# A fused attention and feed-forward block on one core: paired exponentials, a new table of steps, and six unread products per pair

## The chip, the cores and the metric

The kernel runs on one core of a Trainium2 chip. Its engines take instructions each from a queue of its own, in order: TensorE (PE: matrix products and transposes into PSUM; PEld is its weight load), VectorE (DVE), ScalarE (ACT: functions from tables, copies with scale and bias), GpSimd (POOL) and SyncE (SP, which issues the DMAs). They wait for each other by semaphores. The metric is device time in microseconds, less is better; before the change the median of three runs is 438.81 us (438.49 to 439.48).

## The reference

The input is 16 sequences of 256 tokens with 128 features. Cut to what matters:

```python
mod = silu(c) @ wmod                                  # shifts, scales, gates per sequence
h = layernorm(x) * (1 + ca) + sa
Q, K, V = h @ Wq + bq, h @ Wk + bk, h @ Wv + bv       # 8 heads of 16
qq, kq = Q @ Wc2q + bc2q, K @ Wc2q + bc2q             # 8 amplitudes a head
fid = (qq . kq) / (|qq| |kq|)
qw = fid * (1 + 0.1 * sin(pi * fid))
aw = 0.5 * qw + 0.5 * (Q . K) / 4
attn = softmax(aw) @ V @ Wo + bo
x1 = layernorm(h + attn)
qm = (x1 @ W1 + b1) @ Wm + bm
qe = tanh(qm) * cos(qm * pi / 4)
y = layernorm(x1 + (qe @ Wqo + bqo) @ W2 + b2)
x = x + ga * y
h = layernorm(x) * (1 + cb) + sb
f = butterfly(gelu(butterfly(h @ W_exp + b_exp)))     # two chains of 9 stages
x = x + gb * (f @ W_con + b_con + down_bias)
```

## The kernel before

**Work.** Two sequences make a pair of 512 tokens; there are 8 pairs. One body handles the attention tiles of one pair: 8 tiles of 128x1024 scores (two heads with their two key halves each). Stages k = 0 to 7 make the amplitude part: `cosines` (TensorE, four products of 256 columns), Sine (ScalarE, L1143), and a VectorE pass that forms fid * (10 + sin) into `prob` (L1549). Stages k = 8 to 15 make the dot part: `dots` (TensorE, L881; tile m = k - 8), a VectorE pass that adds them to `prob` (L1553), and Exp in place (ScalarE, L1146). Scores have two PSUM buffers, sines two, so TensorE's stage k + 2 waits for VectorE's stage k. Sine 5 below is the Sine of stage 5, dots 2 those of tile 2.

**Steps.** Between stages each engine runs steps of neighbouring pairs, by a table written out by hand: `PLAN[engine][k]` lists what follows stage k - 1 (entry 0 stands ahead of stage 0), for body n, with the pair as an offset (`A_q+1` belongs to pair n + 1). An engine runs its entry when it gets there, and waits for semaphores inside the step. `FINAL` is the table of the last body and of the tail after it; `SETUP` adds one-time work (products that fold the butterfly weights) to bodies 0 and 1. Bodies 2 to 6 hold every kind of step; body n starts with its Sine 0 at 34.6, 80.6, 129.4, 171.8, 216.9, 261.5, 306.0 and 352.3 for n = 0, 1 and so on.

- A steps, first part of the next pair: A_stats and A_norm (layer norm on VectorE and GpSimd), A_h (transposes, then scale and shift), A_qk (amplitudes), A_n2 (norms, on GpSimd's Newton steps), A_hk, A_lk, A_tk (key amplitudes split in 16-bit parts: copy on ScalarE L1069, rest on VectorE, transposes on TensorE L737, copy out on VectorE) and A_hq, A_lq, A_tq for the queries; A_q, A_q1, A_q2 (queries in three bf16 pieces: each a 128x512 product into chainA and an eviction by ScalarE, L1055; the later two subtract the piece just evicted, with -1 on the diagonal, `neg_eye`); A_k, A_k1, A_k2 the same for keys (L1061); A_v; A_hb (ScalarE alone, L1047).
- H0 to H3: probabilities times values (L905), each from two `prob` tiles; E0 and E1: ScalarE's evictions of two of them (L1077).
- P steps, the rest of attention of the pair before: P_o0, P_o1, P_at, P_u, P_x1, P_qm, P_rr (GpSimd), P_sin and P_tanh (ScalarE), P_qe, P_y (TensorE L789 and L790, statistics on VectorE), P_v, P_x2, P_z.
- T steps, the feed-forward part, two pairs back: T_z, T_f0 to T_f3 (product L821, Gelu by ScalarE L1115), T_out (32 products, L806, then VectorE L1491 and GpSimd L1775).

**Tables of functions.** Sine, Gelu and Exp live in different tables; the compiler puts an ACT_TABLE_LOAD where the next function is not in the loaded one. A one-element Silu (L1132) at the start of each body's Sines selects the table.

**Unread products.** The last body and the tail already hold steps W<n>: n products of 128x512 with `neg_eye` whose result nobody reads (L914).

Of the kernel before, what the change touches and what calls it, by code (L numbers as in the profile page):

```python
# [33 lines left out]
ACT = mybir.ActivationFunctionType  # L34
# [28 lines left out]
RSQRT_SEED = float(0x5F3759DF)  # L63


A_STEPS = ("A_stats", "A_norm", "A_h", "A_hb", "A_qk", "A_n2", "A_hk", "A_lk", "A_tk", "A_hq", "A_lq", "A_tq",
           "A_q", "A_q1", "A_q2", "A_k", "A_k1", "A_k2", "A_v")
FIRST_ORDER = {
    "pe": "w12 modulation weights A_h shared w4 biases A_qk w4 A_q turns A_q1 w4 A_q2 w4 A_tk w4 A_tq w2 p0 A_k w4 A_k1 w2",
# [1 line left out]
    "dve": "A_stats scalars A_qk A_n2 A_lk A_lq A_tk weights A_tq gates",  # L71
    "pool": "A_stats A_norm zeros",
}
HEADS, HALVES = ("H0", "H1", "H2", "H3"), ("E0", "E1")
P_STEPS = ("P_o0", "P_o1", "P_at", "P_u", "P_x1", "P_qm", "P_rr", "P_sin", "P_tanh", "P_qe",
           "P_y", "P_v", "P_x2", "P_z")
# [3 lines left out]


PLAN = {
# [5 lines left out]
}  # L88

FINAL = {  # L90
# [4 lines left out]
}  # L95

SETUP = {
# [54 lines left out]
def build(nc, a, out):  # L152

    ctx = ExitStack()
    with ctx:
# [405 lines left out]
        def _(pe):  # L561
# [124 lines left out]
            def chain_a(step, n, q):  # L686
# [12 lines left out]
                elif step == "A_q":  # L699
                    if first(n):  # L700
                        pe.wait_ge(s["A_qk1"], 1)
                        pe.wait_ge(s["w_ident"], 8)
                    else:
                        pe.wait_ge(s["qf_ready"], n + 1)
                    mm(ca_[:, :], wq_d[:, :], h_F[q][:, :], start=True, stop=True).then_inc(s["A_qmm"], 1)  # L705
                elif step in ("A_q1", "A_q2"):
                    piece = HI if step == "A_q1" else MID
                    pe.wait_ge(s["q_ready"], 3 * n + 1 + piece)
                    mm(ca_[:, :], neg_eye[:, :], q_parts[:, piece, :], start=False, stop=True, skip_group_check=True)\
                        .then_inc(s["A_qmm"], 1)  # L710
                elif step == "A_k":
                    pe.wait_ge(s["q_ready"], 3 * n + 3)
                    pe.wait_ge(s["qf_ready"], n + 1)
                    mm(ca_[:, :], wk_d[:, :], h_F[q][:, :], start=True, stop=True).then_inc(s["A_kmm"], 1)  # L714
                elif step in ("A_k1", "A_k2"):
                    piece = HI if step == "A_k1" else MID
                    pe.wait_ge(s["k_ready"], 3 * n + 1 + piece)
                    mm(ca_[:, :], neg_eye[:, :], k_parts[:, piece, :], start=False, stop=True, skip_group_check=True)\
                        .then_inc(s["A_kmm"], 1)
                elif step == "A_v":  # L720
                    pe.wait_ge(s["k_ready"], 3 * n + 3)
                    if first(n):
                        pe.wait_ge(s["w_v"], 16)
                    for t in range(T):
                        last = mm(ca_[:, P * t:P * t + P], h_F[q][:, P * t:P * t + P], wv[:, :], start=True, stop=True)
                    last.then_inc(s["A_vmm"], 1)
                elif step in ("A_tk", "A_tq"):
                    side = step == "A_tk"
                    if first(n):
                        pe.wait_ge(s["q_ready"], 3)  # L730
                    if not side:
                        pe.wait_ge(s["kf_ready"], n + 1)
                    pe.wait_ge(s["A_lo"], 2 * n + 2 - side)
                    for g in range(2):
                        for t in range(T):
                            at = H * t + 4 * g
                            last = nc.tensor.transpose(ca16[:, TOK * g + P * t:TOK * g + P * t + P],  # L737
                                                       parts[:, side, at:at + 4, :, :].rearrange("p h c q -> p (h c q)"),
                                                       ident16[:, :])
                    last.then_inc(s[step], 1)  # L740
# [266 lines left out]
        def _(act):  # L1007
# [110 lines left out]
            def body(n, q, at, general=False):  # L1118
# [14 lines left out]
                for k in range(2 * TILES):  # L1133
                    m = k % TILES
                    if k < TILES:
# [5 lines left out]
                        need(act, s["tile_read"],  # L1141
                             2 * TILES * n + m - 1 if m >= 2 else 2 * TILES * (n - 1) + m + TILES - 1)
                        fn(sines[:, m % 2, :], score[m % 2][:, :], ACT.Sin, scale=SIN_SCALE).then_inc(s["sin_done"], 1)  # L1143
                    else:
                        act.wait_ge(s["tile_read"], 2 * TILES * n + TILES + m + 1)
                        fn(prob[:, m, :], prob[:, m, :], ACT.Exp, scale=0.05).then_inc(s["exp_done"], 1)  # L1146
                    steps(k + 1)
                    for step in setup("act", n, k):
                        if step[0] == "A":
# [698 lines left out]
```

## Time and profile before

| | |
|---|---|
| median of 3 runs | 438.81 us |
| profiled execution | 439.82 us |
| its span, first to last instruction | 437.2 us |
| mean granted TensorE clock | 0.89 |
| busy: PE, PEld | 358.9 us (82%), 250.5 us (57%) |
| busy: DVE, ACT, POOL | 303.1 us (69%), 293.3 us (67%), 229.0 us (52%) |
| chain that ended last, by engine | PE 39%, POOL 19%, DVE 18%, issue 10%, ACT 9% |

Times in the views count from the first instruction. A busy share says how much of the span an engine worked; the chain says what was waited for last. In a line of the timeline the bracket at the end gives the idle time ahead of the instruction and what ended it; matmuls are pipelined and their ends modelled.

### The profile page before, as it was taken

Reading aid. Unit: us, or ns where it says so; the run is one execution under the profiler, and the core shown is the slowest. Engines: PE = TensorE matmul, PEld = TensorE weight load, DVE = VectorE, ACT = ScalarE, POOL = GpSimd, SP = SyncE. Lnnn points to the kernel's source line nnn. Section 1 sums busy time; section 2 is a strip of 40 time slices with the busy share of each in tenths; the row PEclk is TensorE's granted clock in tenths of the full one; section 3 lists DMA queues with packets and bytes.
Section 4 is the critical chain, followed back from the end, with each engine's and each line's share of the span. In section 5 each row is a group of like instructions: output and inputs, shape, how many; then the busy total and the mean of one; then the engine's idle time right before and its main releaser. Section 6 shows DMA issues by size and latency. Waiting matters only on the chain.

```text
span 437.2 us, 7938 instructions
## 1 busy us (share of the span) xinstructions
PE 358.9 (82%) x2531; PEld 250.5 (57%) x2550; DVE 303.1 (69%) x658; ACT 293.3 (67%) x397; POOL 229.0 (52%) x618
## 2 busy tenths in 40 slices
PE   7788687886888898869886997699859977898973
PEld 6767564685646575547463746374636454464743
DVE  3483899586767688867776877687667765584662
ACT  5033458556888788878787878787878686586320
POOL 7206672579567646853776467745771372261220
PEclk9598889999989599979897989798988896699998
DMA  5419820891052937463738263916492549020000
GB/s 97 127 24 126 125 68 3 111 178 26 1 83 44 116 96 96 62 87 97 90 48 102 84 88 52 112 69 94 56 97 63 94 45 115 0 73 1 25 1 28
DMA packets 45008, 31.78 MB, mean 73 GB/s; under 512 B 11504, under 2 KB 43531, under 8 KB 44972
## 3 DMA queue, kind: packets, MB, share of 16 engines
q1 hardware_dynamic: 44944, 31.34, 45.9%
q8 instruction: 17, 0.28, 0.3%
q14 instruction: 19, 0.16, 0.2%
q10 hardware_dynamic: 28, 0.01, 0.0%
HBM read 10.29 MB, written 2.13 MB: 28 GB/s over the span
## 4 chain that ended last, share of the span: by engine, by line
PE 39%; POOL 19%; DVE 18%; issue 10%; ACT 9%; SPq 1%; DMA 1%; POOLq 1%; DVEq 0%; ACTq 0%
PE chainX L806 6%; PE score L881 5%; DVE prob L1553 5%; PE av L905 3%; DVE prob L1549 3%; PE chainP L790 3%; POOL var L1668 3%; PE av L821 2%; ACT sines L1143 2%; DVE stat L1316 2%; PE chainP L789 2%; PE score L961 1%; PE chainX L821 1%; POOL rn L1696 1%; POOL slope L1692 1%
## 5 line engine op out<-in xcount | busy, mean ns | idle before, releaser
L1549 DVE SCALAR_TENSOR_TENSOR prob<-sines,score 128x1024 f32<-128x1024 f32 x64 | 77.3, 1217 | 27.8 <-ACT sines L1143 27.8
L1143 ACT ACTIVATE sines<-score 128x1024 f32<-128x1024 f32 x64 | 65.6, 1025 | 23.0 <-PE score L862 22.9
L1553 DVE SCALAR_TENSOR_TENSOR prob<-score,prob 128x1024 f32<-128x1024 f32 x64 | 75.5, 1215 | 5.6 <-PE score L881 5.3
L1146 ACT ACTIVATE prob<-prob 128x1024 f32<-128x1024 f32 x64 | 66.2, 1048 | 5.6 <-DVE prob L1553 5.4
L862 PE MATMUL score<-qf,kfpad 128*128 128x256 f16 x256 | 41.6, 288 | 15.0 <-DVE prob L1549 11.7
L881 PE MATMUL score<-qs,ks 128*128 128x256 bf16 x256 | 46.2, 320 | 8.2 <-ACT q_parts L1055 2.6
L881 PEld LDWEIGHTS score<-qs,ks 128*128 128x128 bf16 x256 | 26.4, 111 | 28.0 <-DVE prob L1549 8.0
L862 PEld LDWEIGHTS score<-qf,kfpad 128*128 128x128 f16 x256 | 25.4, 105 | 28.3 <-DVE prob L1549 19.0
L1658 POOL TENSOR_TENSOR agg<-stat 128x4 f32<-128x4 f32 x21 | 4.3, 204 | 64.2 <-DVE stat L1316 64.2
L905 PE MATMUL av<-prob,v_T 128*32 128x256 f32 x512 | 34.4, 407 | 1.1 <-ACT o_F L1077 0.8
L1055 ACT ACTIVATE q_parts<-chainA,cols 128x512 bf16<-128x512 f32 x24 | 16.3, 679 | 28.1 <-PE chainA L705 20.2
L806 PE MATMUL chainX<-wdn,g_F 128*128 128x128 f32 x224 | 26.8, 278 | 1.2 <-ACT g_F L1115 1.2
L806 PEld LDWEIGHTS chainX<-wdn,g_F 128*128 128x128 f32 x224 | 25.8, 193 | 1.5 <-ACT g_F L1115 1.5
L905 PEld LDWEIGHTS av<-prob,v_T 128*32 128x32 f32 x512 | 15.5, 117 | 17.5 <-issue 9.6
L1061 ACT ACTIVATE k_parts<-chainA,cols 128x512 bf16<-128x512 f32 x24 | 16.4, 683 | 10.7 <-PE chainA L714 8.4
L1668 POOL TENSOR_TENSOR var<-var,neg_half 128x4 f32<-128x4 f32 x21 | 21.3, 1014 | 1.6
L821 PE MATMUL chainX<-h_F,wup 128*128 128x512 f32 (+1 forms) x34 | 19.0, 643 | 2.8 <-ACT g_F L1115 2.6
L1316 DVE BATCH_NORM_STATS2 stat<-chainP 128x6 f32<-128x128 f32 x60 | 13.4, 284 | 11.1 <-PE chainP L790 10.2
L737 PE MATMUL chainA<-ident,parts 128*128 128x128 f16 x128 | 13.1, 264 | 7.7 <-DVE parts L1397 7.6
L821 PE MATMUL av<-h_F,wup 128*128 128x512 f32 (+1 forms) x26 | 18.2, 792 | 0.0
L1775 POOL TENSOR_TENSOR o_T<-o_T,x2c 128x512 f32<-128x512 f32 x7 | 8.9, 1270 | 17.1 <-DVE o_T L1491 17.1
L1115 ACT ACTIVATE g_F<-chainX,bup 128x512 f32<-128x512 f32 (+1 forms) x17 | 11.5, 674 | 8.2 <-PE chainX L821 8.1
(335 smaller groups left out, 873.7 us busy)
## 6 DMA issues: line engine op xcount, KB each, us to landing
qs<-q_parts SPq DMA_DIRECT2D x64, 128.0 KB, 4.8
ks<-k_parts SPq DMA_DIRECT2D x64, 128.0 KB, 5.1
rows<-gate_rows SPq DMA_DIRECT2D x8, 512.0 KB, 4.0
x_a<-in_L_attn_x SPq DMA_DIRECT2D x8, 256.0 KB, 5.9
kfpad<-kf SPq DMA_DIRECT2D x32, 64.0 KB, 2.5
x_p<-in_L_attn_x SPq DMA_DIRECT2D x8, 256.0 KB, 5.9
out<-o_T SPq DMA_DIRECT2D x7, 256.0 KB, 2.5
prob<-in_L_wmod SPq DMA_DIRECT2D x1, 384.0 KB, 4.3
```

Source lines behind the costliest of these rows:

```text
L806: last = mm(bank[:, P * t:P * t + P], g_F[:, c, P * t:P * t + P], wdn[:, c, :], start=c == 0, stop=c == CH - 1)
L821: mm(bank_up(h, c, alone)[:, toks(h)], wup[:, P * c:P * c + P], h2_F[:, toks(h)], start=True, stop=True)\
L862: last = mm(score[m % 2][:, 512 * u + S * k:512 * u + S * k + S], kfpad[q][:, h, S * b + P * k:S * b + P * k + P], qf[q][:, h // 4, S * b: ...
L881: last = mm(score[m % 2][:, at:at + S], keys, qs[q][:, h, S * b:S * b + S], start=True, stop=True)
L905: last = mm(av[32 * j:32 * j + 32, S * g:S * g + S], v_T[q][:, 2 * b + k, 4 * g + j, :], prob[:, 2 * w + j // 2, 512 * (j % 2) + S * k:512 ...
L1061: fn(k_parts[:, piece, :], ca_[:, :], ACT.Identity, bias=cols[:, BK_D:BK_D + 1]).then_inc(s["k_ready"], 1)
L1143: fn(sines[:, m % 2, :], score[m % 2][:, :], ACT.Sin, scale=SIN_SCALE).then_inc(s["sin_done"], 1)
L1146: fn(prob[:, m, :], prob[:, m, :], ACT.Exp, scale=0.05).then_inc(s["exp_done"], 1)
L1316: last = v.bn_stats(stat[c][:, t, :], tiles[t])
L1549: v.scalar_tensor_tensor(prob[:, m, :], sines[:, m % 2, :], 10.0, score[m % 2][:, :], ALU.add, ALU.mult).then_inc(s["tile_read"], 1)
L1553: v.scalar_tensor_tensor(prob[:, m, :], score[m % 2][:, :], 2.5, prob[:, m, :], ALU.mult, ALU.add).then_inc(s["tile_read"], 1)
L1668: g.tensor_tensor(spread, spread, neg_half[:, ts], ALU.pow).then_inc(sem(sem_agg, h), 1)
```

## The change

Exp of two neighbouring tiles becomes one instruction of 128x2048, issued at the odd stages behind the VectorE pass of the odd tile. `PLAN` is written anew for all engines but SP; `FINAL` loses A_q2 on TensorE (it now ends in the body before) and gains E0 on ScalarE and P_o1 on GpSimd (both moved from the end of the body before). Three new steps on TensorE, A_w0, A_w1 and A_w2, make three, two and one products of `neg_eye` with the highest query piece into chainA, which nobody reads; they wait for A_qk's eviction by VectorE, long past there, and are left out for pair 0.

```diff
+FILL = {"A_w0": 3, "A_w1": 2, "A_w2": 1}
...
 PLAN = {
-    "pe": ["A_q2+0 H0-1 H1-1 A_k+0", "A_k1+0", "P_o0-1 A_k2+0 H2-1 H3-1 A_v+0 P_o1-1 A_h+1", "P_at-1 T_z-2 A_qk+1", "P_u-1 T_f0-2", "T_f1-2", "T_f2-2 P_x1-1", "P_qm-1", "A_tk+1", "T_f3-2", "A_tq+1 T_out-2", "A_q+1", "P_qe-1 A_q1+1", "", "P_y-1", "", ""],
-    "act": ["A_k1+0", "A_k2+0 E1-1 A_v+0", "A_h+1 P_at-1", "T_z-2", "", "T_f0-2 T_f1-2", "P_x1-1 A_hk+1", "A_hq+1 P_sin-1", "T_f2-2 T_f3-2 P_tanh-1", "A_hb+0", "A_q+1", "P_qe-1", "A_q1+1", "", "A_q2+1", "E0+0 A_k+1", ""],
-    "dve": ["P_o0-1", "P_o1-1", "A_qk+1", "P_u-1 A_n2+1", "", "P_x1-1", "P_qm-1 A_lk+1", "A_tk+1", "A_lq+1", "A_stats+2 A_tq+1", "T_out-2", "", "", "", "P_y-1", "", "P_v-1 P_x2-1"],
-    "pool": ["", "", "A_qk+1", "", "P_u-1 A_n2+1 P_rr-1", "", "", "", "", "", "P_tanh-1", "", "", "A_stats+2 T_out-2", "P_y-1 A_norm+2", "P_x2-1", "P_z-1 P_o1+0"],
+    "pe": ["A_k+0 H0-1 H1-1", "A_k1+0", "A_k2+0 H2-1 P_o0-1 H3-1 A_v+0 P_o1-1 A_h+1", "P_at-1 T_z-2 A_qk+1", "P_u-1", "A_w0+1 T_f0-2 T_f1-2", "", "A_w1+1 P_x1-1 A_w2+1 T_f2-2", "P_qm-1 A_tk+1", "T_f3-2", "A_tq+1 T_out-2", "", "A_q+1 P_qe-1", "A_q1+1", "P_y-1 A_q2+1", "", ""],
+    "act": ["A_k1+0 E0-1 A_k2+0", "E1-1 A_v+0", "A_h+1", "P_at-1 T_z-2", "A_hb+0", "T_f0-2 T_f1-2", "", "P_x1-1 A_hk+1", "A_hq+1 T_f2-2 T_f3-2", "P_sin-1 P_tanh-1", "A_q+1", "P_qe-1 A_q1+1", "A_q2+1", "", "", "A_k+1", ""],
+    "dve": ["P_o0-1", "P_o1-1", "A_qk+1", "P_u-1 A_n2+1", "", "P_x1-1", "", "A_lk+1 P_qm-1", "A_tk+1 A_lq+1", "", "A_stats+2 A_tq+1 T_out-2", "", "", "", "P_y-1", "", "P_v-1 P_x2-1"],
+    "pool": ["", "", "", "P_o1-1 A_qk+1", "P_u-1 A_n2+1", "", "", "P_rr-1", "", "P_tanh-1", "", "", "A_stats+2", "", "T_out-2 P_y-1", "A_norm+2 P_x2-1", "P_z-1"],
     "sp": "mod-1 keys+0 next+2 prev+0 amps+1 store-2 queries+1",
 }
...
+                elif step in FILL:
+                    pe.wait_ge(s["A_qk1" if step != "A_w3" else "kf_ready"], n + 1)
+                    for i in range(0 if first(n) else FILL[step]):
+                        mm(ca_[:, :], neg_eye[:, :], q_parts[:, HI, :], start=True, stop=True)
...
-                    else:
+                    elif m % 2:
                         act.wait_ge(s["tile_read"], 2 * TILES * n + TILES + m + 1)
-                        fn(prob[:, m, :], prob[:, m, :], ACT.Exp, scale=0.05).then_inc(s["exp_done"], 1)
+                        both = prob[:, m - 1:m + 1, :].rearrange("p m t -> p (m t)")
+                        fn(both, both, ACT.Exp, scale=0.05).then_inc(s["exp_done"], 2)
```

## Rows read from the trace of the kernel before

**Rows 1.** One body by windows: from:to, length, busy by engine, granted clock, DMA, GB/s.
```profile
171.80:216.85 45.05, 37.60 (x274) 24.98 (x268) 33.70 (x66) 35.56 (x48) 28.32 (x82) 0.89 0.58 85
```

**Rows 2.** Chain of waits, P_y to P_y (start, us, what); last row: VectorE's timeline.
```profile
207.44 0.90 DVE stat L1316 x4
...
222.72 1.48 issue
...
234.81 0.04 ACT parts L1069
...
242.10 3.64 PE chainX L806 x32
...
252.10 0.89 DVE L1316 BATCH_NORM_STATS2 stat<-chainP 128x6 f32<-128x128 f32 x4 [1.03 <-PE chainP L790]
```

**Rows 3.** Stretches of one body by granted clock, columns as in rows 1.
```profile
184.00:190.60 6.60, 4.04 (x25) 2.31 (x23) 3.51 (x8) 4.88 (x7) 5.55 (x17) 1.00 1.19 117
190.70:197.40 6.70, 5.60 (x28) 3.61 (x29) 6.08 (x11) 6.13 (x9) 2.42 (x9) 0.50 0.28 59
...
204.00:207.60 3.60, 3.39 (x19) 2.28 (x20) 2.58 (x4) 3.60 (x6) 0.00 (x0) 1.00 0.72 220
207.80:211.10 3.30, 3.30 (x27) 1.54 (x28) 2.79 (x5) 1.83 (x3) 2.32 (x8) 0.50 0.00 0
```

**Rows 4.** Timeline of that body, TensorE and VectorE: start, us, engine, line, operation.
```profile
180.02 1.02 PE L821 MATMUL chainX<-h_F,wup 128*128 128x512 f32 x2
...
192.83 1.03 PE L881 MATMUL score<-qs,ks 128*128 128x256 bf16 x4 [0.49 <-DVE prob L1549]
...
193.66 1.91 PE L821 MATMUL av<-h_F,wup 128*128 128x512 f32 x2
...
200.91 0.60 PE L881 MATMUL score<-qs,ks 128*128 128x256 bf16 x4
201.20 0.69 DVE L1491 TENSOR_TENSOR o_T<-chainX,rows 128x512 f32<-128x512 f32 x1 [2.06 <-PE chainX L806]
...
201.81 4.61 DVE L1553 SCALAR_TENSOR_TENSOR prob<-score,prob 128x1024 f32<-128x1024 f32 x4
...
204.66 0.31 PE L789 MATMUL chainP<-ident,x_F 128*128 128x128 f32 x1
...
206.92 0.48 PE L790 MATMUL chainP<-wq,qe_F 9*128 9x128 f32 x2
```

**Rows 5.** Timeline of that body and the start of the next, ScalarE.
```profile
189.89 0.63 ACT L1069 ACTIVATE parts<-qn 128x512 f16<-128x512 f32 x1 [1.69 <-POOL qn L1713]
190.43 1.01 ACT L1143 ACTIVATE sines<-score 128x1024 f32<-128x1024 f32 x1
...
193.67 1.28 ACT L1115 ACT_TABLE_LOAD   x1
194.97 0.69 ACT L1115 ACTIVATE g_F<-chainX,bup 128x512 f32<-128x512 f32 x1
...
197.73 1.06 ACT L1146 ACTIVATE prob<-prob 128x1024 f32<-128x1024 f32 x1
...
206.01 1.99 ACT L1146 ACTIVATE prob<-prob 128x1024 f32<-128x1024 f32 x2
...
216.87 1.01 ACT L1143 ACTIVATE sines<-score 128x1024 f32<-128x1024 f32 x1
...
219.70 0.60 ACT L1064 ACTIVATE v_T<-chainA 128x512 f32<-128x512 f32 x1 [0.76 <-PE chainA L725]
```

**Rows 6.** Timeline, ScalarE at the start and TensorE in the tail.
```profile
5.58 3.60 ACT L1022 ACTIVATE kfpad<-zero 128x4096 f16<-128x4096 f32 x1
...
413.07 5.35 PE L914 MATMUL score<-q_parts,neg_eye 128*128 128x512 bf16 x24
```

**Rows 7.** Timeline of the last body, ScalarE.
```profile
365.54 0.21 ACT L1097 ACTIVATE qm_tanh<-qm 128x32 f32<-128x32 f32 x1
...
380.66 1.28 ACT L1115 ACT_TABLE_LOAD   x1
```

More of the change, by code:

```diff
@@ L63 @@
 RSQRT_SEED = float(0x5F3759DF)
-A_STEPS = ("A_stats", "A_norm", "A_h", "A_hb", "A_qk", "A_n2", "A_hk", "A_lk", "A_tk", "A_hq", "A_lq", "A_tq",
+A_STEPS = ("A_stats", "A_norm", "A_h", "A_hb", "A_qk", "A_n2", "A_w0", "A_w1", "A_w2", "A_hk", "A_lk", "A_tk", "A_w3", "A_hq", "A_lq", "A_tq",
            "A_q", "A_q1", "A_q2", "A_k", "A_k1", "A_k2", "A_v")
```

6 rows, old and new, of the table FINAL are left out of this document.

## The prediction

> **What bounds the kernel now.** I read the windows of one body first. Bodies 2 to 6 hold every step; in the one from 171.80 to 216.85 no engine is full: of 45.05 us TensorE is busy 37.60, ScalarE 35.56, VectorE 33.70 and GpSimd 28.32 [rows 1]. So a body lasts as long as a closed path of waits through several engines, and the chain of waits shows which. It runs from the statistics behind P_y (VectorE, 207.44) through GpSimd's small operations to the key amplitudes, whose copy A_hk on ScalarE starts at 234.81, and from there over Sine, VectorE, the dots and T_out on TensorE to the next P_y statistics at 252.10 [rows 2]. I cut the path into two legs. Leg one, P_y statistics to A_hk, is 27.4 us; GpSimd waits 1.48 us in it for A_qk [rows 2]. Leg two, A_hk to the next P_y statistics, is 252.10 - 234.81 = 17.3 us [rows 2].
>
> Then the granted clock by stretches. It is 1.00 (2.4 GHz) up to 190.6, 0.50 (1.2 GHz) from 190.7 to 197.4, 1.00 again, and 0.50 once more from 207.8 to 211.1 [rows 3]. Ahead of the first fall TensorE was busy 4.04 of 6.60 us, ahead of the second 3.39 of 3.60, most of that with P_y's transposes and 9-row products [rows 3, 4]. The first low stretch lies wholly in leg two: the 256-column dots take 1.03 there instead of 0.60 us, a T_f step 1.91 instead of 1.02 [rows 4]. The second lies at the head of leg one, on H0 and H1.
>
> **The change, part by part.** *Paired exponentials.* Two of 128x1024 back to back take 1.99 us [rows 5]. No row shows one of 128x2048; between 1.06 us for 1024 columns [rows 5] and 3.60 us for 4096 (a copy) [rows 6] a straight line gives 1.06 + 1024 x 0.83 ns = 1.91. Four pairs save 0.3 us of ScalarE a body, or at worst nothing. The even tile now waits for the odd one, up to a VectorE pass of 1.15 us (4.61 for four) [rows 4]. Heads are formed from tile pairs, so none starts later for it; an eviction queued behind the last pair does, by up to 0.9. I take zero for both together.
>
> *Sine ahead of A_hk.* Today A_hk stands between Sine 5 and Sine 6, and ScalarE idles 1.69 us there for GpSimd [rows 5]. Now Sine 6 comes first, and behind A_hk come Sine 7, A_hq, a table load, T_f2 and T_f3. Counted from the start of A_hk: Sine 7 starts at 0.54, A_hq at 1.5, the load at 2.1, T_f2 at 3.4, T_f3 at 4.0, and it ends at 4.7 (0.54 from 189.89 to 190.43, Sine 1.01, load 1.28, T_f 0.69) [rows 5]. Today T_f2 starts at 194.97 - 189.89 = 5.08, and T_f3 ends at about 6.4 [rows 5]. T_out needs T_f3, so it can start 1.7 us sooner if TensorE is there. It is: A_tk at 1.4 (A_hk 0.63 [rows 5], and about as much on VectorE), dots 0 right behind, since the VectorE pass of tile 6, for which they wait today, is over by then, T_f3 (1.02), dots 1, A_tq by 4.8. T_out, 3.64 us [rows 2], ends at 8.6; today its reader on VectorE starts at 201.20 - 189.89 = 11.3 [rows 4]. Then TensorE goes on: dots 2 and 3 to 9.8, A_q (512 columns as T_f) to 10.8, P_qe to 11.4, dots 4 and A_q1 to 12.2, dots 5 to 12.8; VectorE, with T_out's eviction (0.69) and 1.15 for a tile, keeps ahead of these (P_qe's four small products are taken as dots). P_qe's eviction ends at 12.1, and P_y, 207.40 - 204.66 = 2.7 us [rows 4], ends at 15.5. Leg two is 207.44 - 189.89 = 17.55 us in the body of these rows [rows 2, 5]; with 15.5 it is **-2.05 us**. At half clock as today dots 0, T_f3, dots 1 and A_tq cost 1.0 us more on the path, which leaves -1.0.
>
> *One more table load.* P_sin moves behind T_f2 and T_f3. In the last body tanh stands between two Sines and takes 0.21 us, without a load [rows 7], so P_tanh costs none; but P_sin after Gelu does, and the load for Exp stays: six loads of 1.28 us [rows 5] a body in place of five. The new one lies behind T_f3 and ahead of the first exponentials, which then start at 4.7 + 1.28 + 0.4 + 1.28 = 7.7 after A_hk; today they start at 197.73 - 189.89 = 7.84 [rows 5]. Price on the path zero, and 1.28 if ScalarE runs late there for another reason. In the trace a load is followed at once: it starts at 193.67, takes 1.28, and T_f2 starts at 194.97 [rows 5]. The Trainium skill (ScalarE: Activation LUTs, section What ACT_TABLE_LOAD costs) gives a switch 2.66 us, a drain of 1.38 included, which speaks against this edit; the trace shows no such gap. By the page the first exponentials would end at 11.0 and hold the eviction of A_q, ready at 10.8, by 0.2 us a body, 1 us in all.
>
> *Six unread products.* The same product runs at the kernel's end: 24 in 5.35 us, 0.22 each [rows 6]. Six are 1.3 us of TensorE a body, 2.7 at half clock. Three stand ahead of T_f0, three around P_x1, in the stretch in which TensorE idles 2.56 of 6.60 us [rows 3]; T_f0 to T_f2 (1.02 each) move later into the same stretch. So they cost nothing, at worst the 0.65 of three products if T_f0 is then late for ScalarE. They put work where there was least of it ahead of the first fall, and I take it that the first low stretch goes in most bodies. The -2.05 assumes this.
>
> *A_q2, A_k, E0 and A_k2.* A_q2 leaves the head of leg one for a place right behind P_y; ScalarE waits for it in either place. Exponentials 4 and 5 are now queued behind its eviction, and H2 behind these; SP's query copies go out sooner. A_k now stands ahead of H0 and H1, E0 and A_k2 ahead of Sine 0. If the clock falls behind P_y as today, A_k runs at 1.2 GHz instead of the heads. Counted from P_y's end: A_q2 and dots 6 and 7 (1.03 each) to 2.5, A_k to 4.1, its eviction 4.9, the last pair of exponentials 6.8, A_k1 and its eviction 7.8, E0 8.4, A_k2 9.1, load 10.4, Sine 0 at 10.5; today it starts 216.87 - 207.44 = 9.43 behind the statistics [rows 2, 5]. In return the wait of 0.76 us ahead of A_v's eviction [rows 5] goes, and A_k2's eviction (about 0.6) no longer stands between Sine 0 and Sine 1: 1.3 us. Together -0.2, taken as zero. If that low stretch goes as well, A_k ends at 2.4, the last exponentials, held by VectorE alone, at 5.4, and Sine 0 comes at 8.8; GpSimd's wait of 1.48 us [rows 2] then vanishes from leg one: -1.5 more.
>
> The cyclic order of GpSimd's steps and SP's list stay as they are, so no queue is moved past. In bodies 0 and 1 T steps are missing and the folds run; I take zero, between -2 and +1 for each. In the last body two loads among T_f2, the first exponentials and T_f3 go (380.66 and the next), 2.6 us that T_out waits for [rows 7]; but VectorE still has its dots to pass, so I take -0.5, between -2.6 and +1.
>
> **The sum.** Five bodies at -2.05 are -10.25, the last -0.5: -10.75 on the profiled execution's 439.82 us, 429.1. The median of the runs lies 1.0 under that execution, so 428.
>
> **The rivals.** *The products don't hold the clock.* For it: a stretch in which TensorE was 94% busy was followed by a fall [rows 3], so being busy does not keep the clock by itself. Against: these are full 128-row products, P_y's are not. Leg two then keeps -1.0: 5.5 us in all, 433. The Trainium skill (TensorE: Matmul & The Clock Gate, section Why this matters for your kernels) lays a fall to idle gaps between bursts of matmuls; by that rule short products that close no long gap change nothing, which is this rival's result. The second fall in the trace, behind a busy stretch, does not agree with it.
>
> *Both low stretches go*, since A_q2 follows P_y and all phases shift: -3.5 a body, 18 us, 421. Against: one product more behind P_y is little.
>
> *Slower: the low stretch stays and T_out moves into it.* It spans 18.9 to 25.6 us behind the body's start at 171.8 [rows 3]; T_out, today 242.10 - 216.87 = 25.2 behind its own [rows 2, 5], would start at 18.1 + 4.7 = 22.8. 2.8 us of it at half clock add 1.4, and dots, T_f3 and A_tq the 1.0 above: leg two gains nothing (+0.35). ScalarE, late by then, pays part of the added load, and A_k at half clock holds Sine 0. About +0.8 a body, 4 us: 443 less the 1.0, 442. It decides from the point at which the clock falls ahead of dots 0 and is still low at T_out. For it: no row shows six such products holding the clock in mid-kernel.
>
> *Nothing comes of it*: leg one takes back what leg two gives, because VectorE and ScalarE meet GpSimd at A_qk anyway. 439. Against: GpSimd waits in leg one, so leg one has room.
>
> **How the numbers follow.** Forecast 0.40 (its own range 424 to 431), clock not held 0.20, both gone 0.18, slower 0.14, nothing 0.08. What a measurement of this kernel tells from no change is about 0.2%, 0.9 us. Faster: 0.40 + 0.20 + 0.18 = 0.78; within 0.2%: 0.07 of the last case; slower: 0.14 and the 0.01 left. The range goes down to 421 less 2 for bodies 0 and 1 and up to 439, which leaves out most of the slower case: 419 to 439.
>
> **What would show it.** Body windows of about 43 us; granted clock 1.00 from Sine 7 to T_out's end and a fall only behind P_y; six loads a body, the added one ahead of P_sin; ScalarE's wait ahead of A_hk below 1 us; T_out starting about 4.8 us behind A_hk; Exp rows of 128x2048 at about 1.9 us. I would be wrong if T_out takes well over 3.64 us, if ScalarE's waits for A_q or A_q2 grow by more than the 1.3 us saved, or if GpSimd's wait for A_qk grows as leg two shrinks.

## The result, and the profile after

The changed kernel takes 423.37 us (median of 4 runs, 416.4 to 425.05) against 439.14 of the kernel before: ratio 0.9539, 95% interval [0.9412, 0.9666], which is a gain of some 20 us. I had forecast 428.0, a gain of 10.75. Ratios here and below leave out executions more than 1.5% above a kernel's fastest, medians keep them, and the profiled execution (424.56 us, span 421.8) is among those left out, so I compare lengths of legs and bodies, and name the clock where it differs.

The page of the changed kernel: busy time of each engine, the granted clock in tenths over 40 slices, the chain by engine, and the group of the paired exponentials.

```profile
PE 353.1 (84%) x2565; PEld 248.6 (59%) x2592; DVE 301.2 (71%) x658; ACT 294.0 (70%) x368; POOL 226.4 (54%) x618
...
PEclk9589899999999988999998889989999997999997
...
PE 42%; DVE 20%; POOL 17%; issue 10%; ACT 10%; POOLq 1%; another core or an unknown queue 0%; ACTq 0%; DVEq 0%
...
L1152 ACT ACTIVATE prob<-prob 128x2048 f32<-128x2048 f32 x32 | 60.9, 1903 | 0.7 <-DVE prob L1559 0.5
```

No engine works much less than before: TensorE and ScalarE are as busy to within 6 us, and the span is 15.4 shorter. Where that lies shows when both spans are cut at Sine 0 of bodies 2 and 7: bodies 0 and 1, bodies 2 to 6, the last body with the tail. First the kernel before, then the changed one (columns as in rows 1).

```profile
34.31:129.25 94.94, 76.75 (x624) 58.58 (x629) 69.89 (x128) 58.62 (x80) 60.11 (x160) 0.93 0.53 78
129.25:352.22 222.97, 187.53 (x1349) 124.67 (x1351) 164.99 (x310) 178.37 (x236) 132.14 (x366) 0.89 0.56 83
352.22:437.20 84.98, 67.09 (x409) 43.13 (x412) 47.65 (x147) 44.76 (x68) 26.35 (x61) 0.90 0.19 34
```

```profile
35.22:127.95 92.73, 76.46 (x637) 57.14 (x645) 69.36 (x127) 58.16 (x73) 59.40 (x157) 0.98 0.57 81
127.95:340.55 212.60, 185.27 (x1370) 124.72 (x1376) 164.48 (x313) 182.47 (x220) 129.61 (x367) 0.94 0.57 87
340.55:421.80 81.25, 63.54 (x409) 41.46 (x412) 47.22 (x147) 41.71 (x62) 26.57 (x61) 0.93 0.17 34
...
170.21:211.26 41.05, 36.27 (x279) 24.48 (x277) 32.82 (x64) 36.39 (x44) 25.64 (x71) 0.96 0.57 87
...
188.50:192.00 3.50, 3.42 (x15) 2.06 (x16) 3.38 (x6) 2.69 (x4) 1.31 (x6) 0.52 0.38 79
...
243.00:246.50 3.50, 3.50 (x21) 2.30 (x19) 2.51 (x5) 2.27 (x3) 0.00 (x0) 0.99 0.61 174
185.00:188.50 3.50, 1.52 (x13) 1.28 (x12) 2.42 (x4) 2.27 (x4) 2.32 (x6) 0.99 1.19 132
```

So the start gives +0.9, bodies 0 and 1 -2.2, the five steady bodies -10.4, the last one -3.7. The body of [rows 1] takes 41.05 us now; the low stretch of [rows 3] in its leg two is still there, from 188.5 to 192.0, but 3.5 us long where it was 6.7. The last two lines are what stood ahead of two of the falls, and come back below.

The chain of waits through that body, and GpSimd's steps around A_qk in the next:

```profile
187.16 0.64 ACT parts L1074
...
192.95 3.75 PE chainX L811 x32
...
203.02 0.90 DVE stat L1322 x4
...
217.07 1.23 POOL xB L1729
218.34 1.04 POOL sq L1714
```

It is the closed path of [rows 2]: A_hk, T_out, P_y's statistics, GpSimd. Leg two is 203.02 - 187.16 = 15.86 us where it was 17.55, and GpSimd's square, which reads A_qk, follows the step ahead of it at once, where the chain had stood for 1.48 us. Over bodies 2 to 6 leg two went from 17.17 to 16.02 us on average, leg one from 27.24 to 26.10. ScalarE in the same body:

```profile
187.16 0.63 ACT L1074 ACTIVATE parts<-qn 128x512 f16<-128x512 f32 x1 [1.23 <-POOL qn L1719]
187.70 1.00 ACT L1148 ACTIVATE sines<-score 128x1024 f32<-128x1024 f32 x1
188.60 0.62 ACT L1074 ACTIVATE parts<-qn 128x512 f16<-128x512 f32 x1
189.24 1.28 ACT L1120 ACT_TABLE_LOAD   x1
190.54 0.69 ACT L1120 ACTIVATE g_F<-chainX,bup 128x512 f32<-128x512 f32 x1
192.10 0.69 ACT L1120 ACTIVATE g_F<-av,bup 128x512 f32<-128x512 f32 x1 [0.88 <-PE av L826]
192.81 1.28 ACT L1098 ACT_TABLE_LOAD   x1
194.10 0.23 ACT L1098 ACTIVATE qm_sin<-qm_r 128x32 f32<-128x32 f32 x1
194.35 1.28 ACT L1102 ACT_TABLE_LOAD   x1
...
195.78 1.89 ACT L1152 ACTIVATE prob<-prob 128x2048 f32<-128x2048 f32 x1
```

Counted from A_hk, T_f2 starts at 3.38 (forecast 3.4, before 5.08 [rows 5]) and the first exponentials at 8.62 (7.7, before 7.84). T_f3 waits 0.88 for TensorE, which makes its product at half clock; T_out's first product, at 192.84, starts 5.7 us behind A_hk.

### The profile page after: what moved, and what is told of

Same layout as the page of the kernel before. It is cut to its first block, busy times and chain, and to the rows that moved or that the text cites. A ratio compares the mean times of both kernels' runs of the same rounds, so it can differ in the third digit from the quotient of the medians.

```text
span 421.8 us, 7995 instructions
## 1 busy us (share of the span) xinstructions
PE 353.1 (84%) x2565; PEld 248.6 (59%) x2592; DVE 301.2 (71%) x658; ACT 294.0 (70%) x368; POOL 226.4 (54%) x618
## 4 chain that ended last, share of the span: by engine, by line
PE 42%; DVE 20%; POOL 17%; issue 10%; ACT 10%; POOLq 1%; another core or an unknown queue 0%; ACTq 0%; DVEq 0%
PE chainX L811 5%; DVE prob L1559 5%; PE score L886 3%; ACT prob L1152 3%; PE chainP L795 3%; PE score L966 3%; PE av L910 3%; PE chainA L742 2%; POOL var L1674 2%; PE av L826 2%; DVE prob L1555 2%; DVE stat L1322 2%; PE chainA L698 2%; DVE parts L1403 2%; PE chainP L794 1%
## 5 line engine op out<-in xcount | busy, mean ns | idle before, releaser
L1555 DVE SCALAR_TENSOR_TENSOR prob<-sines,score 128x1024 f32<-128x1024 f32 x64 | 76.7, 1216 | 18.0 <-ACT sines L1148 16.9
L1152 ACT ACTIVATE prob<-prob 128x2048 f32<-128x2048 f32 x32 | 60.9, 1903 | 0.7 <-DVE prob L1559 0.5
L867 PE MATMUL score<-qf,kfpad 128*128 128x256 f16 x256 | 39.9, 281 | 12.9 <-DVE prob L1555 12.4
L886 PE MATMUL score<-qs,ks 128*128 128x256 bf16 x256 | 40.4, 293 | 5.1 <-DVE prob L1559 5.1
L867 PEld LDWEIGHTS score<-qf,kfpad 128*128 128x128 f16 x256 | 22.6, 100 | 31.7 <-DVE prob L1555 25.6
L910 PE MATMUL av<-prob,v_T 128*32 128x256 f32 x512 | 33.3, 387 | 4.0 <-ACT o_F L1082 2.6
L886 PEld LDWEIGHTS score<-qs,ks 128*128 128x128 bf16 x256 | 25.0, 105 | 18.2 <-DVE prob L1559 6.8
L910 PEld LDWEIGHTS av<-prob,v_T 128*32 128x32 f32 x512 | 14.3, 111 | 22.0 <-issue 12.0
L742 PEld LDWEIGHTS chainA<-ident,parts 128*128 128x128 f16 x128 | 10.3, 118 | 14.0 <-DVE parts L1403 9.8
L826 PE MATMUL chainX<-h_F,wup 128*128 128x512 f32 (+1 forms) x34 | 17.4, 594 | 1.0 <-ACT g_F L1120 0.8
L966 PE MATMUL score<-ident 128*128 128x128 f32 x80 | 16.2, 374 | 2.3 <-POOL ident L1627 1.9
```

The costliest lines, as they stand in the source:

```text
L826: mm(bank_up(h, c, alone)[:, toks(h)], wup[:, P * c:P * c + P], h2_F[:, toks(h)], start=True, stop=True)\
L867: last = mm(score[m % 2][:, 512 * u + S * k:512 * u + S * k + S], kfpad[q][:, h, S * b + P * k:S * b + P * k + P], qf[q][:, h // 4, S * b: ...
L886: last = mm(score[m % 2][:, at:at + S], keys, qs[q][:, h, S * b:S * b + S], start=True, stop=True)
L910: last = mm(av[32 * j:32 * j + 32, S * g:S * g + S], v_T[q][:, 2 * b + k, 4 * g + j, :], prob[:, 2 * w + j // 2, 512 * (j % 2) + S * k:512 ...
L966: mm(score[1][:, 512:512 + P], ident[:, :], ident[:, :], start=True, stop=True)
L1152: fn(both, both, ACT.Exp, scale=0.05).then_inc(s["exp_done"], 2)
```

## The experiments

Two theories. *Mine, as recorded:* the gain is Sine 6's place in leg two, held up by the products' clock; pairs, load and head of leg one are nothing. *The rival:* leg one's new head and the pairs carry a part, and the products do nothing. Each run was timed beside the kernel before, and its ratio is to that. The runs come from five rounds on different chips, and the kernel before has medians of 437.7 to 441.1 in them, so medians of different rounds compare to about 3 us only. A ratio that stands on few of the runs says on how many. Legs are means over bodies 2 to 6 (VectorE's P_y statistics, ScalarE's A_hk); "last" runs from Sine 0 of the last body to the end. Legs and "last" are those of the one profiled execution of each kernel.

| kernel | median us | ratio, 95% interval | leg one | leg two | last |
|---|---|---|---|---|---|
| before | 438 to 441 | | 27.24 | 17.17 | 85.0 |
| changed, again | 422.91 | 0.9541 [0.948, 0.9601] | 25.97 | 15.29 | 84.4 |
| no products | 425.89 | 0.9661 [0.9612, 0.9709] | 26.26 | 15.62 | 81.3 |
| twelve products | 419.66 | 0.9519 [0.9475, 0.9563] | 26.01 | 15.36 | 81.5 |
| twelve, more in last body | 419.48 | 0.9597 [0.9563, 0.9632] | 26.25 | 14.97 | 80.4 |
| before + products | 440.98 | 1.0003 [0.9967, 1.0039] | 27.82 | 17.28 | 84.9 |
| old feed-forward places | 426.52 | 0.9586 [0.9532, 0.9641], 2 of 6 runs | 26.13 | 16.25 | 81.4 |
| A_hk ahead of Sine 6 | 441.54 | 1.0037 [0.9992, 1.0082] | 25.99 | 18.20 | 81.9 |
| the same, twelve products | 440.69 | 1.0011 [0.9977, 1.0045] | 26.05 | 18.15 | 82.2 |
| A_hk and A_lk ahead | 435.69 | 0.9797 [0.9727, 0.9867], 2 of 12 runs | 26.28 | 17.23 | 84.6 |
| before + Sine 6 | 439.74 | 0.9929 [0.9877, 0.9982] | 27.21 | 16.99 | 85.0 |
| old head | 435.0 | (ten runs 433.7 to 436.9, one 426.7) | 28.62 | 15.64 | 81.4 |
| before + head | 447.08 | 1.0151 [1.0085, 1.0216] | 28.27 | 16.85 | 82.8 |
| old A_q2 | 438.27 | 0.9814 [0.9754, 0.9873], 3 of 12 runs | 27.88 | 15.91 | 82.1 |
| single exponentials, seven loads | 434.55 | 0.9818 [0.975, 0.9886] | 26.16 | 16.41 | 85.5 |
| single exponentials, six loads | 424.31 | 0.9636 [0.9588, 0.9684] | 26.06 | 15.61 | 82.7 |
| order alone | 427.5 | 0.9729 [0.9683, 0.9776] | 25.97 | 15.62 | 82.5 |
| five loads | 427.73 | 0.9693 [0.9637, 0.9749] | 26.12 | 16.13 | 82.2 |

**The products.** Taken out of the changed kernel, put alone into the kernel before, and doubled; the changed kernel ran beside them.

```diff
-FILL = {"A_w0": 3, "A_w1": 2, "A_w2": 1}
+FILL = {"A_w0": 0, "A_w1": 0, "A_w2": 0}
```

> The new table and the paired exponentials without the six unread products. Clock theory (the products hold the clock through leg two and give about half of the gain): 428 to 434 us, leg two near 16.5 us, granted clock 0.50 from dots 0 to T_out in most bodies. Order theory (the new order gives it all, the products nothing): 418 to 424 us as with them, leg two 15.5 to 16.

> The kernel before with nothing but the six products, three ahead of T_f1, two ahead of P_x1 and one behind it. Clock theory: the first low stretch goes in most bodies, leg two falls from 17.2 by about 1 us, 431 to 435 us. Order theory: 438 to 440 us, as before. If the products only move the fall: 438 to 443 us with the low stretch on T_out.

> The changed kernel unaltered, timed again beside the others. If its time follows the number of low stretches, runs between 415 and 426 us, each lower by about a quarter of a microsecond for each microsecond less at half clock. If its spread has another cause, the mean clock does not go with the time.

> Twelve products a body in place of six (6, 4, 2) in the same places. Clock theory: fewer falls ahead of leg two, 414 to 420 us, unless the 1.3 us more of TensorE delay T_f0 and P_x1: then 422 to 428. Order theory: the same as with six or 1 to 5 us slower.

In the old order they do nothing: 1.0003, and the low stretch stays. In the new order the medians go 425.89, 422.91, 419.66 with none, six and twelve, and the mean granted clock of the executions goes 0.915 to 0.926, 0.928 to 0.962, 0.953 to 0.962. So the products are worth 3 us, and twelve 6, by the clock. Little of that is seen in leg two, where I had put it. The profiled executions without products and with twelve differ by 6.1 us of span. Bodies 0 and 1, in these two lines, make 5.2 of it; bodies 2 to 6 take 210.0 and 208.9 us, and in both executions two of these five have no low stretch in leg two.

```profile
34.24:131.68 97.44, 79.69 (x628) 60.16 (x633) 69.55 (x127) 58.40 (x72) 59.88 (x159) 0.91 0.57 80
34.32:126.60 92.28, 77.53 (x649) 57.10 (x657) 69.23 (x127) 58.20 (x72) 60.59 (x159) 1.00 0.58 83
```

One execution of each does not settle where the products work: the run with single exponentials and seven loads has twelve of them too and takes over 97 us in bodies 0 and 1. Six products hold the clock in some executions only. Where it holds, a whole body of the changed kernel, timed again, runs at full clock (first line); the second line is from the last body of that same execution:

```profile
251.79:292.60 40.81, 34.87 (x274) 23.59 (x274) 32.80 (x63) 36.30 (x45) 26.62 (x76) 1.00 0.60 90
...
349.50:363.50 14.00, 12.79 (x41) 6.91 (x42) 6.28 (x9) 6.28 (x10) 3.88 (x15) 0.51 0.37 43
```

Four bodies of that execution have no low stretch; leg two takes 14.86 to 14.87 us in them and leg one 25.97 to 26.07. The next edit makes more products, six each in two places of the last body as well (into av, unread):

```diff
+                elif step == "A_w4":
+                    pe.wait_ge(s["o_ready"], PB * n)
+                    for i in range(6):
+                        mm(av[:, :], neg_eye[:, :], q_parts[:, HI, :], start=True, stop=True)
```

> Twelve products a body and twelve more in the last body (entry 5 and 6, into a free bank). If the clock is what is left: the low stretch of 7 us at the start of the last body's second half goes, 2 to 3 us less than with twelve a body: 415 to 419 us. If the last body waits for VectorE and ScalarE anyway: 418 to 421 us.

Its last body is the shortest of all, 80.4 us, but the median is that of twelve products, and the ratio is no better.

**Sine 6.** The first edit put A_hk back ahead of Sine 6 in the changed kernel; the second put P_x1's eviction, A_hk and Sine 6 in their old order, with twelve products.

```diff
-"", "P_x1-1 A_hk+1",
+"A_hk+1", "P_x1-1",
...
-"", "P_x1-1 A_hk+1",
+"P_x1-1 A_hk+1", "",
```

> The changed kernel with A_hk ahead of Sine 6 again (P_x1 stays behind it), the rest unaltered. If Sine 6 ahead of A_hk is what shortens leg two: Sine 6 and P_x1 now stand between A_hk and T_f3, leg two grows by 1.0 to 1.7 us in bodies without a low stretch (14.9 to about 16.3), 428 to 434 us. If the gain comes from the clock or from leg one: 418 to 425 us, as the changed kernel.

> Twelve products, all as in the changed kernel, but P_x1's eviction and A_hk ahead of Sine 6, exactly in the old order (the earlier run with A_hk ahead of Sine 6 also had P_x1's eviction behind it). If Sine 6's place is worth what I worked out, 2.05 us of leg two in each of five bodies: 430 to 434. If that earlier run lost its time by P_x1: 421 to 426.

All of the gain goes, more than my 2.05 us a body: leg two is longer than in the kernel before. The cause is in the second one's rows, of TensorE (A_tk), VectorE (the pass of tile 6, then A_lk) and ScalarE (A_hk, then Sines 6 and 7):

```profile
237.88 0.82 PE L742 MATMUL chainA<-ident,parts 128*128 128x128 f16 x8 [3.62 <-DVE parts L1403]
```

```profile
236.00 1.22 DVE L1555 SCALAR_TENSOR_TENSOR prob<-sines,score 128x1024 f32<-128x1024 f32 x1 [3.21 <-ACT sines L1148]
237.14 0.68 DVE L1403 TENSOR_TENSOR parts<-qn,parts 128x512 f16<-128x512 f32 x1
```

```profile
234.34 0.63 ACT L1074 ACTIVATE parts<-qn 128x512 f16<-128x512 f32 x1 [2.13 <-POOL qn L1719]
234.87 1.92 ACT L1148 ACTIVATE sines<-score 128x1024 f32<-128x1024 f32 x2
```

VectorE's new order has A_lk behind the pass of tile 6. That pass needs Sine 6, which now stood behind A_hk's wait for GpSimd. So A_tk started 3.54 us behind A_hk (234.34), where it starts 1.42 behind in the changed kernel. These two runs show that ScalarE's and VectorE's places belong together, not what Sine 6 is worth. So the last run moved A_lk as well:

```diff
-"", "A_lk+1 P_qm-1",
+"A_lk+1", "P_qm-1",
```

> As the last run (twelve products, P_x1's eviction and A_hk ahead of Sine 6), but A_lk too ahead of VectorE's pass of tile 6. In the last run VectorE's A_lk stood behind that pass, which needs Sine 6, which stood behind A_hk: a stall that neither kernel has. If Sine 6's place alone is worth the 2.05 us of leg two that I worked out, leg two is about 17 us against 14.9 to 15.7 and the time 429 to 433. If the stall made most of it, leg two is near 15.5 to 16 and the time 421 to 426.

Leg two is 17.23 against 15.36: 1.9, near my 2.05, but not by the order alone. In its two bodies with a short low stretch (3.5 us) leg two is 16.28 and 16.93, where the changed kernel with as short a stretch has 15.48 to 15.93; so 0.4 to 1.5 us is the order, and the rest is that low stretches of 6.5 to 7 us came back in the other three. The median is up 16 (by the ratios 12), of which 5 x 1.9 = 9.4 stand in leg two and 3.1 in the last body, where the low stretch is 13.5 us again. At one mean clock, 0.953, an execution of this run took 426.3 us and one of the changed kernel with twelve products 419.11, so about 7 us are there without a difference in the clock. And Sine 6 put alone into the kernel before:

```diff
-"P_x1-1 A_hk+1", "A_hq+1 P_sin-1", "T_f2-2 T_f3-2 P_tanh-1",
+"", "P_x1-1 A_hk+1", "A_hq+1 T_f2-2 T_f3-2 P_sin-1 P_tanh-1",
```

> The kernel before with only Sine 6 put ahead of A_hk, and T_f2 and T_f3 ahead of P_sin (six table loads): no products, no pairs, old head, old TensorE order. If the order of ScalarE shortens leg two by itself, leg two goes from 17.2 to about 15.5 to 16 us and the time to 431 to 434, unless leg one takes it back. If leg one takes it back without the new head (GpSimd's wait for A_qk grows, as in the run with the old head), or if T_out moves into the low clock stretch without the products, the time lies at 438 to 442. The two gains alone add up to that of the change only if neither needs the other: 438 less 5 less 7 is 426.

A miss for my theory: leg two gains 0.2. The low stretch, 6.5 to 7 us long, lies on it in every body, and T_out starts 6.8 us behind A_hk, where it had been 7.0. It is no clean test of Sine 6 either. P_x1's eviction moved behind Sine 6 with A_hk, while TensorE's old table has P_qm, which needs it, ahead of the cosines of stage 7. So Sine 7 waits for these and starts 1.63 us behind A_hk, where the changed kernel has 0.54:

```profile
192.05 0.63 ACT L1069 ACTIVATE parts<-qn 128x512 f16<-128x512 f32 x1 [0.77 <-POOL qn L1713]
193.68 1.02 ACT L1143 ACTIVATE sines<-score 128x1024 f32<-128x1024 f32 x1 [1.00 <-PE score L862]
```

**The feed-forward places.** T_f0 to T_f2 on TensorE where they were.

```diff
-"P_u-1", "A_w0+1 T_f0-2 T_f1-2", "", "A_w1+1 P_x1-1 A_w2+1 T_f2-2",
+"P_u-1 T_f0-2", "A_w0+1 T_f1-2", "T_f2-2", "A_w1+1 P_x1-1 A_w2+1",
```

> The changed kernel with T_f0, T_f1 and T_f2 on TensorE one, one and two entries earlier again (six unread products kept). If the later T_f steps, not the six products, keep the clock up ahead of leg two: the first low stretch is 6.8 us again in most bodies as in the kernel before, 426 to 431 us, leg two 16 to 17. If the places don't matter: 418 to 425 us.

Its runs reach from 418.4 to 434.4, with the clock from 0.964 to 0.901: not slower where the clock holds, but it holds less often. The profiled one has low stretches of 7 us in two bodies.

**The head of leg one.** Put back in the changed kernel, put alone into the kernel before, and A_q2 alone put back, on TensorE and on ScalarE (twelve products).

```diff
-"pe": ["A_k+0 H0-1 H1-1",
+"pe": ["H0-1 H1-1 A_k+0",
-"act": ["A_k1+0 E0-1 A_k2+0", "E1-1 A_v+0",
+"act": ["A_k1+0 E0-1", "A_k2+0 E1-1 A_v+0",
```

> The changed kernel with the head of leg one as before: H0 and H1 ahead of A_k on TensorE, A_k2's eviction behind Sine 0. If this reordering gives the 1.1 us that leg one lost: leg one 26.0 to 27.2 us, 427 to 432 us. If A_q2's earlier place gives it: leg one stays near 26, 418 to 425 us.

> The kernel before with only the head of leg one reordered: A_k on TensorE ahead of H0 and H1, E0 and A_k2 on ScalarE ahead of Sine 0; A_q2, Sine 6, the exponentials and the feed-forward steps stay. If the head shortens leg one by itself (A_k2's eviction and the wait ahead of A_v's no longer stand between Sine 0 and Sine 1, 1.1 to 1.3 us), leg one goes from 27.2 to about 26.1 us and the time to 432 to 435. If its gain is only the clock's (the low stretches that its absence brought back), or needs the shorter leg two, leg one stays near 27 and the time lies at 437 to 440.

```diff
-"P_y-1 A_q2+1", "", ""]
+"P_y-1", "", ""]
...
-"pe": ["A_k+0 H0-1 H1-1",
+"pe": ["A_q2+0 A_k+0 H0-1 H1-1",
```

> Twelve products, pairs, everything as in the changed kernel, but A_q2 in its old place (on TensorE behind the dots of tile 7, just ahead of A_k; on ScalarE behind pair 2). If A_k ahead of H0 and H1 pays only with A_q2 out of the way (A_k then stands in TensorE's order and waits for A_q2's eviction): leg one grows by 1 to 3 us, 427 to 437. If A_q2's place is worth nothing, as I took it: 419 to 421.

Leg two stays short, leg one grows by 2.5 (old head) and 1.9 us (old A_q2). The head alone makes the kernel before slower, by 1.5%. In all three runs GpSimd's wait for A_qk is the difference: leg one less this wait is 25.8 to 26.0 us in every body. At one clock (0.961 and 0.960) the old head takes 426.7 us and the changed kernel 419.7. The rows of the run with the old A_q2 say why: TensorE, then Sine 0, 11.6 us behind P_y's last product.

```profile
211.39 1.89 PE L886 MATMUL score<-qs,ks 128*128 128x256 bf16 x8
213.07 0.63 PE L710 MATMUL chainA<-q_parts,neg_eye 128*128 128x512 bf16 x1
214.56 2.07 PE L715 MATMUL chainA<-h_F,wk_d 128*128 128x512 f32 x2 [0.85 <-ACT q_parts L1060]
```

```profile
223.10 1.01 ACT L1148 ACTIVATE sines<-score 128x1024 f32<-128x1024 f32 x1
```

A_k needs chainA, which A_q2's eviction has to leave; standing ahead of H0 and H1, it holds them too, at half clock. In the old order H0 and H1 filled that wait. A_k's place pays only with A_q2 behind P_y. No run put both back together in the changed kernel.

**Exponentials and loads.** All with twelve products, but the third, which has none. The first edit makes the exponentials single; the second goes with it and puts P_sin and P_tanh ahead of exponential 0; these two without products leave the new order alone; the last edit, by itself, gives five loads.

```diff
-                    elif m % 2:
+                    else:
...
-"A_hq+1 T_f2-2 T_f3-2", "P_sin-1 P_tanh-1",
+"A_hq+1 T_f2-2 T_f3-2 P_sin-1 P_tanh-1", "",
...
-"A_hq+1 T_f2-2 T_f3-2", "P_sin-1 P_tanh-1",
+"A_hq+1 P_sin-1 T_f2-2 T_f3-2", "P_tanh-1",
```

> The changed kernel with twelve products a body (the steadiest so far, 419.7 us) and one exponential of 128x1024 for each tile again, in place of one for two. My step: the pairs are worth 0.3 us of ScalarE a body and nothing on the path, so 419 to 421. The rival: the pairs save the evictions behind them a wait, over 0.5 us a body on the path, so 423 or more; or they cost it (an even tile waits for the odd one), so 416 to 418.

> Twelve products a body, single exponentials, and P_sin and P_tanh ahead of exponential 0 (the run with single exponentials had them behind it, so it paid a seventh load and an exponential ahead of P_qe). If the pairs' gain was this place: 419 to 422. If the pairs do it themselves, by the evictions behind them: 428 to 434.

> All the new places of the steps, without products and without pairs; P_sin and P_tanh stand ahead of exponential 0, so there are six table loads. If the order carries the gain: 424 to 429, as with the pairs (425.9). If the pairs carry a part of it: 431 to 436. If neither order nor pairs do anything alone: 437 to 441.

> The changed kernel with twelve products a body and P_sin ahead of T_f2 and T_f3 again, so five table loads of 1.28 us in place of six, and T_f2 later by P_sin's 0.2 us. My step: the sixth load is hidden, so 419 to 421. The rival: it stands on the path ahead of the first exponentials and the eviction of A_q, so about 1 us a body comes back, 412 to 415. A second rival: P_sin waits for P_qm's reader on VectorE ahead of T_f2 and delays T_out, so 423 or more.

The first was not the single edit that I took it for: with an exponential of tile 0 ahead of P_sin the table goes to Exp and back, a seventh load. The second is clean: 424.31 against 419.66, and leg two 15.26 in bodies without a low stretch against 14.86. ScalarE with single exponentials, then with pairs (A_hk, the exponential, P_qe's eviction):

```profile
189.15 0.63 ACT L1074 ACTIVATE parts<-qn 128x512 f16<-128x512 f32 x1 [1.24 <-POOL qn L1718]
...
200.04 1.05 ACT L1151 ACTIVATE prob<-prob 128x1024 f32<-128x1024 f32 x1
200.98 0.57 ACT L1105 ACTIVATE qe_F<-chainP 9x512 f32<-9x512 f32 x1
```

```profile
268.22 0.63 ACT L1074 ACTIVATE parts<-qn 128x512 f16<-128x512 f32 x1 [1.21 <-POOL qn L1719]
...
279.11 0.57 ACT L1105 ACTIVATE qe_F<-chainP 9x512 f32<-9x512 f32 x1
```

With pairs nothing is issued at the even stage, so P_qe's eviction, which P_y waits for, comes 10.89 us behind A_hk and not 11.83. The last body and the tail have eight table loads with single exponentials and six with pairs, and T_out in that body starts 27.9 against 25.7 to 25.8 us behind Sine 0, with and without products. Without products the pairs' worth is 427.5 against 425.89, whose intervals overlap. With five loads P_sin stands ahead of T_f2 and waits for GpSimd:

```profile
235.06 0.23 ACT L1098 ACTIVATE qm_sin<-qm_r 128x32 f32<-128x32 f32 x1 [1.06 <-POOL qm_r L1745]
```

T_out then starts 5.98 us behind A_hk (237.92 - 231.94), with six loads 4.69 (272.91 - 268.22), and leg two is 16.15 to 14.86.

## Why the prediction was right and wrong

**The two legs: right.** The runs move one leg and leave the other: Sine 6 leg two, the head leg one.

**The sum: right in the five bodies by accident.** I had -10.25 there and the profiled execution shows -10.4, but leg two gave -1.15 a body where I had -2.05, and leg one -1.14 where I had zero. The rival in which the products don't hold the clock had leg two at -1.0, and that is this execution. Where the clock holds, leg two gives 17.17 - 14.87 = 2.3 and leg one 1.2, and that is the rival in which both low stretches go; the fastest run, 416.4, lies under its 421 and under my range. My sum lacks 1.5 us a body there, and 1.2 of them are leg one's.

**The step that failed: "A_q2, A_k, E0 and A_k2 ... Together -0.2, taken as zero."** The mechanism was right, a term of its sum was not. I had A_q2 and dots 6 and 7 until 2.5 us behind P_y's end, the dots wholly at half clock, and Sine 0 at 10.5. The changed kernel in a body whose clock falls there, TensorE (P_y's last products, A_q2, dots 6 and 7), then Sine 0 and A_hk on ScalarE:

```profile
245.41 0.48 PE L795 MATMUL chainP<-wq,qe_F 9*128 9x128 f32 x2
245.82 0.39 PE L710 MATMUL chainA<-q_parts,neg_eye 128*128 128x512 bf16 x1
246.05 1.53 PE L886 MATMUL score<-qs,ks 128*128 128x256 bf16 x8
```

```profile
255.51 1.00 ACT L1148 ACTIVATE sines<-score 128x1024 f32<-128x1024 f32 x1
...
272.35 0.63 ACT L1074 ACTIVATE parts<-qn 128x512 f16<-128x512 f32 x1 [1.22 <-POOL qn L1719]
```

The dots are done 1.7 us behind P_y's last product, the fall coming at 246.5, in their midst. Sine 0 is 255.51 - 245.93 = 9.6 behind the statistics, 0.9 sooner than I had it and hardly later than before, and of the 1.3 us taken out behind Sine 0 1.1 come through (A_hk at 272.35, 16.84 behind it; before 234.81 - 216.87 = 17.94). GpSimd's wait for A_qk is at most 0.57 us in bodies 2 to 6. A second thing I did not see is a floor: leg one is 25.7 to 26.0 in bodies 3 to 6 wherever that wait is gone, in the kernel before too (its one body whose head has the full clock, 25.88), because GpSimd's own steps (20.0 us busy) and its waits for VectorE, which stay the same, fill it. So my "-1.5 more" was worth 0.5. And "ScalarE waits for it in either place" had A_q2's move at nothing, while without it the head costs 1.9 us a body.

**The products: half right.** They cost nothing. "I take it that the first low stretch goes in most bodies" held in four of five bodies of one profiled execution and in none of the other, where it is about 3.4 us long in four and 6.8 in one. That a shorter stretch, or none, comes with the new order was not in my sum: without products nine of ten bodies have it too, so the products are not what shortens it there. The Trainium skill (TensorE: Matmul & The Clock Gate, section Why this matters for your kernels) lays such falls to long idle gaps between bursts of matmuls. Neither fall is that case: ahead of the one at 188.5 TensorE was busy 1.52 of 3.50 us, but with no gap over 1.5 us, shorter than the Trainium skill means; ahead of the one at 246.5 it was busy 3.50 of 3.50.

**The pairs: wrong.** Taken as zero, they are worth 0.4 us of leg two by P_qe's eviction, and in medians 4.7 us with twelve products, which the two loads fewer in the last body are a part of. **The added load: right** at zero, though not where I had it: the last load of a body stands ahead of P_tanh, at 194.35, and serves the exponentials; P_sin's move behind T_f3 is even what frees T_out, 1.29 us a body, which my price of Sine 6 had contained without saying so. The drain of 1.38 us that the Trainium skill (ScalarE: Activation LUTs, section What ACT_TABLE_LOAD costs) puts into a switch does not show here either: T_f3 from 192.10 for 0.69, the load from 192.81 for 1.28, P_sin at 194.10.

**The last body: -0.5 forecast, -3.7 measured.** The two loads went, and gave what I said: in the execution whose low stretch there is 14.0 us, about as long as before, the last body takes 84.35 us, 0.6 less. With a low stretch of about 7 us it takes 81.25; the rest is the clock. Bodies 0 and 1, -2.2, lay within their bounds, but move with the clock by more than that (92.3 to 97.4 us above).

**What I said would show it.** Exponentials of 1.90 us, six loads and T_out 4.7 us behind A_hk at full clock did. ScalarE's wait ahead of A_hk is 1.23 us, not below 1: Sine 6 fills a part of a wait that GpSimd sets.

**Open.** What makes the low stretch shorter in the new order is not isolated: the old A_q2, the old head and the old A_hk with A_lk unmoved keep it at 3 to 3.5 us in leg two, the old feed-forward places bring 7 us back in two of five bodies, the old A_hk and A_lk in three. Twelve products gave the steadiest time, 418.67 to 420.77; that they beat the changed kernel where its clock holds is not shown (intervals above).

## What to carry to other kernels

On a closed path price each move together with what the other engines' written order puts behind it: A_k's, A_q2's, A_hk's and A_lk's places each cost several us when their partner's is left as it was, and pay only in company, so a change of order should be judged, and undone, in such groups. Then ask of every leg where its floor is and of every low clock stretch which leg it lies on; a sum that comes out right in total can be made of two wrong terms. Pairing instructions on an engine pays by the eviction that no longer stands behind one, more than by the instruction saved.

## What the runs showed of the hardware

One kernel's time follows the mean granted clock of the execution: the changed kernel's ten runs go from 416.4 us at 0.970 over 422.2 at 0.946 to 426.9 at 0.928. A leg two that takes 14.9 us without a low stretch takes 15.5 to 15.9 with 3.4 us at half clock in it and 16.9 to 17.0 with 6.8. Products that nobody reads narrow this spread (twelve: 418.7 to 420.8) in an order that leaves the path short, and do nothing in the old one. The clock fell behind stretches in which TensorE was busy throughout as well as behind half idle ones.
